# GpSimd's rows of indirect transfers wait at every third for a result of TensorE to be taken

**Profile.** The page is one execution under the profiler, slowest core; times in us unless marked ns, Lnnn a source line. Parts: engine busy times, 40 slices in busy tenths (PEclk is TensorE's granted clock), DMA queues, the critical chain, the costliest instruction groups (busy, mean ns, idle before and its releaser), DMA issues.

```text
span 774.9 us, 13116 instructions
## 1 busy us (share of the span) xinstructions
PE 639.5 (83%) x3647; PEld 491.0 (63%) x3647; DVE 448.9 (58%) x1882; ACT 329.3 (42%) x1038; POOL 367.6 (47%) x377
## 2 busy tenths in 40 slices
PE   4451799999989999856987779999998865989996
PEld 4441798886767658756987654466663754456674
DVE  6621356696899987522444331567753875166774
ACT  2220355757866534322543200545532741074551
POOL 0466346345312273455445546266662246445676
PEclk9665899999999989878999759999999997899999
DMA  9651466335103113434677211634397011454330
GB/s 306 230 173 53 118 194 200 112 92 187 48 1 80 45 43 106 127 112 143 174 211 244 69 32 60 186 90 127 94 260 193 17 33 48 116 150 168 98 98 13
DMA packets 85879, 93.95 MB, mean 121 GB/s; under 512 B 12152, under 2 KB 65307, under 8 KB 85552
## 3 DMA queue, kind: packets, MB, share of 16 engines
q1 hardware_dynamic: 73648, 74.23, 33.0%
q0 software_dynamic: 10880, 15.07, 5.8%
q10 hardware_dynamic: 1280, 3.81, 1.5%
HBM read 64.18 MB, written 33.76 MB: 126 GB/s over the span
## 4 chain that ended last, share of the span: by engine, by line
PE 57%; DVE 14%; issue 9%; another core or an unknown queue 9%; POOL 3%; DMA 3%; ACT 3%; ACTq 1%; DVEq 0%; SPq 0%; POOLq 0%
PE ps L901 9%; PE ps L829 8%; PE ps L894 8%; PE ps L821 7%; PE ps L921 6%; PE ps L843 3%; PE ps L876 2%; PE ps L736 2%; PE ps L869 2%; PE ps L778 2%; PE ps L884 2%; PE ps L908 2%; PE ps L811 1%; ACT ht L1499 1%
## 5 line engine op out<-in xcount | busy, mean ns | idle before, releaser
L1606 POOL DMA_INDIRECT xs<-X,IDX x128 | 125.1, 977 | 144.6 <-issue 69.9
L1499 ACT ACTIVATE ht<-ps,CL 128x128 f32<-128x128 f32 x336 | 93.4, 377 | 138.5 <-PE ps L821 59.4
L1610 POOL DMA_INDIRECT y<-yt,xi x84 | 83.4, 993 | 109.6 <-DVE yt L1242 98.6
L829 PE MATMUL ps<-W,ht 128*128 (+1 forms) x672 | 95.6, 296 | 13.8 <-ACT ht L1499 7.3
L829 PEld LDWEIGHTS ps<-W,ht 128*128 128x128 f32 x672 | 88.2, 208 | 20.3 <-issue 19.8
L821 PE MATMUL ps<-xt,w1s 128*128 128x128 f32 x672 | 90.1, 287 | 7.2 <-DVE xt L1236 3.4
L821 PEld LDWEIGHTS ps<-xt,w1s 128*128 128x128 f32 x672 | 84.5, 201 | 9.9 <-issue 4.5
L921 PE MATMUL ps<-MT,KC 128*128 128x512 f32 x136 | 66.0, 641 | 8.6 <-remote 5.5
L1236 DVE COPY xt<-ps 128x128 f32<-128x128 f32 x84 | 24.1, 287 | 76.7 <-issue 36.5
L811 PE MATMUL ps<-KC,xh 128*128 128x128 f32 x84 | 25.2, 300 | 40.1 <-issue 17.3
L921 PEld LDWEIGHTS ps<-MT,KC 128*128 128x128 f32 x136 | 26.8, 204 | 41.5 <-issue 30.3
(11 more groups left out here) (214 smaller groups left out, 1316.2 us busy)
## 6 DMA issues: line engine op xcount, KB each, us to landing
w1s<-in_w SPq DMA_DIRECT2D x84, 256.0 KB
W<-in_w1x SPq DMA_DIRECT2D x17, 512.0 KB
wx<-in_w1x SPq DMA_DIRECT2D x15, 512.0 KB
X<-y SPq DMA_DIRECT2D x24, 256.0 KB, 4.6
xs<-ZX SPq DMA_DIRECT2D x32, 185.0 KB
xi<-xs SPq DMA_DIRECT2D x84, 66.0 KB
x<-xs SPq DMA_DIRECT2D x22, 148.0 KB
X<-in_x SPq DMA_DIRECT2D x8, 264.0 KB, 6.9
```

The source lines that it names most:

```text
L829: r = e.matmul(ps[TILE_BANKS[i % len(TILE_BANKS)]][:, 0:P], HT[i % NHT][:, c, :], W02[:, bass.ds(r0 * F + c * P, P)], start=(c == 0), stop ...
L1499: r = e.activation(HT[i % NHT][:, c, :], ps[TILE_BANKS[i % len(TILE_BANKS)]][:, c * P:(c + 1) * P], ACT.Gelu, bias=CL[:, bass.ds(r0 * 4 + ...
L1606: return e.indirect_dma_start(dst, bass.IndirectOffsetOnAxis(ap=IDX[:, n:n + 1], axis=0), X[:, n, 0:w], None, bounds_check=hi, oob_is_err= ...
L1610: return e.indirect_dma_start(dst, bass.IndirectOffsetOnAxis(ap=ix, axis=0), src, None, bounds_check=hi_home, oob_is_err=False, engine_sem ...
```

**Starting point.**

| what | value |
|---|---|
| time, median of 3 runs | 773.45 us (764.64 to 776.19) |
| the profiled execution: its time, its span | 776.5 us, 774.9 us |
| TensorE busy | 639.5 us, 83% |
| VectorE busy | 448.9 us, 58% |
| ScalarE busy | 329.3 us, 42% |
| GpSimd busy | 367.6 us, 47%, of it 125.1 us in 128 `send`s and 83.4 us in 84 `home`s |
| chain that ended last | PE 57%, DVE 14%, issue 9%, another core or an unknown queue 9% |

**Computes.**

```python
x = L0_attn_hidden_states                                  # (16, 256, 128)
x = x + 0.5 * _L0_ffn_ref(_layernorm(x), wr, br, w1, b1, w2, b2)      # each token to one of 8 experts
x = x + _L0_attn_ref(_layernorm(x), ...)                   # conv, cumulative means, gelu
x = x + 0.5 * _L0_ffn_ref(_layernorm(x), wr, br, w1, b1, w2, b2)
x = x + 0.5 * _L1_ffn_ref(_layernorm(x), gate_w, w1, w2)   # 16 experts, capacity 320 tokens
x = x + _L1_attn_ref(_layernorm(x), ...)                   # recurrence along the sequence
x = x + 0.5 * _L1_ffn_ref(_layernorm(x), gate_w, w1, w2)
```

**Modification.** GpSimd's list gets 50 steps `pace.i`, each a wait for a semaphore that VectorE or ScalarE raises when it has read a given result of TensorE out of PSUM: `pcopy`, `tgelu`, `agelu`, `erela` are ScalarE's; `plog`, `tn`, `tx`, `ty`, `q1`, `q3`, `erelv`, `eout`, `rscan`, `rout` mostly VectorE's. They stand behind every third transfer of most rows. The order of every other step, on every engine, is the same.

```diff
+PACE = [
+    ("pcopy", 6),
+    ("plog", 6),
+    ("tn", 5),
+    ("tgelu", 1),
+    ("ty", 1),
+    ("tx", 5),
+    ("tx", 8),
+    ("tgelu", 8),
...
+    ("pcopy", 18),
+    ("q3", 6),
+    ("pcopy", 21),
+    ("q3", 10),
+    ("q3", 14),
+    ("q3", 16),
...
     "pool": """
-send.0 send.1 send.2 send.3 send.4 send.5 send.6 send.7 send.8 send.9 send.10 send.11 send.12 send.13 send.14 send.15 send.16 send.17 send.18 send.19
...
+send.0 send.1 send.2 pace.0 send.3 send.4 send.5 pace.1 send.6 send.7 send.8 send.9 send.10 pace.2 send.11 send.12 send.13 pace.3 send.14 send.15
+send.16 pace.4 send.17 send.18 send.19 pace.5 send.20 send.21 send.22 pace.6 send.23 send.24 send.25 pace.7 send.26 send.27 send.28 send.29 send.30
...
+home.77 send.64 pace.23 send.65 send.66 send.67 pace.24 home.78 home.79 home.80 pace.25 home.81 home.82 home.83 pace.26 send.68 send.69 send.70 pace.27
+send.71 send.72 send.73 pace.28 send.74 send.75 send.76 pace.29 send.77 send.78 send.79 pace.30 send.80 send.81 send.82 pace.31 send.83 send.84 send.85
+send.86 send.87 send.88 send.89 send.90 send.91 send.92 send.93 send.94 send.95 epow.0 epow.1 epow.2 epow.3 epow.4 epow.5 ehome.0 ehome.1 epow.6
...
             for stage, i in ORDER["pool"]:
-                if stage == "ppow":
+                if stage == "pace":
+                    POOL.wait_ge(sem(PACE[i][0]), PACE[i][1])
+                elif stage == "ppow":
```

More of the change, by code:

```diff
@@ L97 @@
 RG_SUM = E0 * len(RG_NAMES)
+PACE = [
[7 more added lines that the diff above has]
+    ("tgelu", 8),
+    ("tx", 9),
+    ("ty", 26),
+    ("agelu", 22),
+    ("plog", 10),
+    ("tx", 46),
+    ("ty", 45),
+    ("tn", 52),
+    ("tgelu", 51),
+    ("tn", 57),
+    ("tn", 58),
+    ("tgelu", 56),
+    ("ty", 56),
+    ("tn", 63),
+    ("tx", 63),
+    ("ty", 62),
+    ("tx", 82),
+    ("ty", 80),
+    ("tgelu", 83),
+    ("pcopy", 18),
[4 more added lines that the diff above has]
+    ("q3", 16),
+    ("enorm", 8),
+    ("enorm", 12),
+    ("erelv", 27),
+    ("erela", 31),
+    ("eout", 32),
+    ("rout", 3),
+    ("q1", 77),
+    ("rscan", 12),
+    ("q1", 91),
+    ("rscan", 16),
+    ("pcopy", 30),
+    ("q3", 32),
+    ("erela", 37),
+    ("eout", 42),
+    ("eout", 58),
+    ("erela", 63),
+    ("erelv", 64),
+    ("eout", 64),
+]
 WARM = [
@@ L298 @@
     "pool": """
-send.0 send.1 send.2 send.3 send.4 send.5 send.6 send.7 send.8 send.9 send.10 send.11 send.12 send.13 send.14 send.15 send.16 send.17 send.18 send.19
-send.20 send.21 send.22 send.23 send.24 send.25 send.26 send.27 send.28 send.29 send.30 send.31 home.0 home.1 home.2 home.3 home.4 home.5 home.6 home.7
-home.8 home.9 home.10 home.11 home.12 home.13 home.14 home.15 home.16 home.17 home.18 home.19 apow1.0 home.20 home.21 apow1.1 home.22 home.23 home.24
-home.25 home.26 home.27 home.28 apow2.0 apow2.1 home.29 home.30 home.31 home.32 home.33 home.34 home.35 home.36 apow3.0 home.37 home.38 apow3.1 home.39
@@ L303 @@
[L303 to L314, removed]
@@ L315 @@
-ehome.26 epow.31 ehome.27 ehome.28 ehome.29 ehome.30 ehome.31""",
+send.0 send.1 send.2 pace.0 send.3 send.4 send.5 pace.1 send.6 send.7 send.8 send.9 send.10 pace.2 send.11 send.12 send.13 pace.3 send.14 send.15
+send.16 pace.4 send.17 send.18 send.19 pace.5 send.20 send.21 send.22 pace.6 send.23 send.24 send.25 pace.7 send.26 send.27 send.28 send.29 send.30
+send.31 home.0 home.1 home.2 home.3 home.4 pace.8 home.5 home.6 home.7 home.8 home.9 home.10 home.11 home.12 home.13 home.14 home.15 home.16 home.17
@@ new lines @@
+home.18 home.19 apow1.0 home.20 home.21 apow1.1 home.22 home.23 home.24 pace.9 home.25 home.26 home.27 home.28 apow2.0 apow2.1 home.29 home.30 home.31
+home.32 home.33 home.34 home.35 home.36 apow3.0 home.37 home.38 apow3.1 home.39 home.40 apow1.2 apow1.3 apow1.4 apow1.5 apow2.2 apow1.6 apow1.7 apow2.3
+apow3.2 apow2.4 apow2.5 apow3.3 apow2.6 ppow.0 apow2.7 apow3.4 apow3.5 send.32 send.33 send.34 apow3.6 send.35 send.36 send.37 pace.10 send.38 send.39
+ppow.1 send.40 send.41 send.42 pace.11 send.43 apow3.7 send.44 send.45 send.46 ppow.2 send.47 ppow.3 send.48 send.49 send.50 pace.12 send.51 home.41
@@ new lines @@
+home.42 pace.13 home.43 home.44 send.52 send.53 home.45 pace.14 home.46 home.47 send.54 pace.15 send.55 send.56 send.57 pace.16 home.48 home.49 send.58
+pace.17 home.50 home.51 send.59 pace.18 send.60 home.52 send.61 pace.19 send.62 send.63 home.53 pace.20 home.54 home.55 home.56 pace.21 home.57 home.58
+home.59 pace.22 home.60 home.61 home.62 home.63 home.64 home.65 home.66 home.67 home.68 home.69 home.70 home.71 home.72 home.73 home.74 home.75 home.76
+home.77 send.64 pace.23 send.65 send.66 send.67 pace.24 home.78 home.79 home.80 pace.25 home.81 home.82 home.83 pace.26 send.68 send.69 send.70 pace.27
@@ new lines @@
+send.71 send.72 send.73 pace.28 send.74 send.75 send.76 pace.29 send.77 send.78 send.79 pace.30 send.80 send.81 send.82 pace.31 send.83 send.84 send.85
+send.86 send.87 send.88 send.89 send.90 send.91 send.92 send.93 send.94 send.95 epow.0 epow.1 epow.2 epow.3 epow.4 epow.5 ehome.0 ehome.1 epow.6
+ehome.2 epow.7 ehome.3 pace.32 ehome.4 epow.8 ehome.5 epow.9 ehome.6 epow.10 epow.11 ehome.7 pace.33 ehome.8 epow.12 epow.13 ehome.9 epow.14 ehome.10
+pace.34 ehome.11 epow.15 ehome.12 pace.35 ehome.13 ehome.14 pace.36 ehome.15 send.96 send.97 send.98 pace.37 send.99 send.100 send.101 send.102 pace.38
@@ new lines @@
+send.103 send.104 send.105 pace.39 send.106 send.107 send.108 send.109 send.110 pace.40 send.111 send.112 send.113 pace.41 send.114 send.115 send.116
+send.117 send.118 pace.42 send.119 send.120 send.121 pace.43 send.122 send.123 send.124 send.125 send.126 send.127 epow.16 epow.17 epow.18 epow.19
+epow.20 epow.21 ehome.16 pace.44 ehome.17 epow.22 ehome.18 epow.23 ehome.19 pace.45 ehome.20 epow.24 ehome.21 epow.25 epow.26 ehome.22 epow.27 ehome.23
+epow.28 ehome.24 epow.29 ehome.25 epow.30 ehome.26 epow.31 ehome.27 pace.46 ehome.28 pace.47 ehome.29 pace.48 ehome.30 pace.49 ehome.31""",
```

**Predicted.** Where the change acts, it took no engine's work to bound the kernel, but standstills during GpSimd's transfer rows. Terms of 10, 8, 9 and 5 us made 32 us, from 773 to about 742 us, between 718 and 768 us.

**Outcome.** New time over old: 0.9743, so faster.

The changed kernel takes 754.61 us (median of 10 runs, 745.8 to 763.04) where the kernel before takes 772.63 us (10 runs beside it): a ratio of 0.9743, 95% interval 0.969 to 0.9795. The ratio leaves disturbed executions out, which the medians contain. The profiled execution took 750.65 us, with a span of 749.0 us.

The account below looks back on a forecast made before the run.

Parts of the forecast that it names:

- The main cause: During GpSimd's long rows of transfers, signals from TensorE reach VectorE and ScalarE late, so engines stand still until the row ends.
- A wait after three transfers would let them through: In GpSimd's rows: a wait after three transfers lets TensorE's late signals through and cuts the standstills; 32 us in all.
- First row: First long row of transfers: the 17.62 us standstill shrinks, but its last transfers wait for first-group tiles; 10 us counted.
- Near 450 us: Around 450 us GpSimd idles 9.34 us for a held-up routing result, which bounds the gain; 8 us counted.
- Near 335 us and the like: Standstill pieces near 335 us and others like it, to be cut by the waits; 9 us counted.
- Recurrent block and last feed-forward: Gain from the waits in the recurrent block and the last feed-forward; 5 us counted.
- The way to the other side: Rows do not cause the standstill; each of 50 waits delays transfers some 0.3 us; about 788 us; slower by over 2%: 0.08.

**Why the prediction was right, and where its sizes were off.**

It said that the standstills of TensorE, VectorE and ScalarE come from GpSimd's unbroken rows of transfers, by signals of TensorE that arrive late, and that waits after three transfers would cut them: 742 us, faster. Measured were 754.61 us against 772.63 us, ratio 0.9743 (0.969 to 0.9795), inside the range of 718 to 768 us and the way that was forecast. The gain, 18 us between the medians, is well short of the 31 us forecast, so the mechanism was right and the sizes were not.

**The main cause held.** While GpSimd issues indirect transfers back to back, many of the semaphores that TensorE raises come late (in the kernel before, 44 of 87 recorded ones came over 0.5 us late behind the second transfer of a row); a pause of 0.94 us between transfers lets them through, whether or not it waits for a result. Three measurements show it. With the 50 waits replaced by 50 operations of GpSimd of 0.74 us, which wait for nobody, the kernel took 748.66 us against 776.4 us (ratio 0.9615, interval 0.9517 to 0.9712), and VectorE went on 0.83 us after such a pause had begun. With 50 fills of 0.13 us it took 781.53 against 777.68 us (1.0023): a gap of 0.31 us is too short, one of 0.94 us is enough. And a row of 12 extra transfers whose indices were all out of bounds, so that no data were written, put off GpSimd's next real transfer in the recurrent block by 10.5 us; with the data written it was 10.4 us. Of these, 2.3 and 1.7 us are TensorE's lower granted clock at the block's start. What on the chip holds the signals was not found.

**"A wait after three transfers would let them through" was right only for waits that are still open.** Of the 50, 25 had been met when GpSimd came to them and left a gap of at most 0.36 us, hardly more than the 0.31 us that did not help. In the first row (32 tiles of the first feed-forward) nine transfers went out in one go, from 44.15 to 55.35 us, and VectorE stood for 5.82 us and ScalarE, until 57.38 us, for 10.01 us. That fits that operations that wait for nothing gained no less: each one is a pause.

**The sum was 32 us (773 less 32 is 741, written as about 742); the two profiled executions differ by 25.9 us, the medians by 18.0 us.** The execution profiled before lies 3.9 us above its median and the one after 4.0 us below, so the terms below, read from that pair, are together 7.9 us too large. The bounds beside them are from further traces: those with the code of the kernel before in the stretch, and a second one of the changed kernel.

- First row: 10 us counted, 4.0 us measured up to the second feed-forward's first transfer (243.3 to 249.6 us in four traces without the waits, 241.9 and 243.0 us with them). This is the term that was mis-sized most. At the ninth result home the kernel was 7.6 us ahead, at the twentieth 6.2 us. The waits that were open kept GpSimd for 2.34, 3.26, 2.92 and 1.53 us, and the row's last transfer started at 76.60 us instead of 71.10 us. The loss between the twentieth result and the second feed-forward was not followed up.
- Near 450 us, the first routing of the 16 experts: 8 counted, bounded by GpSimd's idle 9.34 us; 9.3 us measured (66.9 to 68.9 us in three traces without the waits, 59.6 and 61.0 us with them).
- Near 335 us and the like: 9 counted, 10.2 us measured over the second feed-forward (164.8 to 167.3 us in four traces without, 156.7 and 157.1 us with).
- Recurrent block and last feed-forward: 5 counted, 2.5 us measured from the 16 experts' first result home to the last one (268.4 and 269.6 us in two traces without, 266.0 and 268.9 us with, so it may be less). 10 of the 18 waits there had been met.

**The way to the other side,** that each wait would only delay transfers by some 0.3 us, did not happen: a wait that has been met leaves the gap as it was, 0.30 us.

**A single wait is worth little.** With only the wait that took 2.40 us near 430 us, the kernel took 774.55 against 776.4 us (0.9986, interval 0.9939 to 1.0033). The wait then lasted 6.25 us, as the held-back work had to be done in it. The gain of the changed kernel comes from many waits together; which of them are needed was not tried one by one.

**What to carry to other kernels.**

Where engines stand still for nothing that the profile shows ("issue", "remote") and go on as soon as GpSimd's row of indirect transfers ends, put pauses into the row; by this kernel a pause of 0.94 us after every third transfer is enough, and 0.31 us is not. A wait makes a pause only if it is still open, so by these runs a small operation of GpSimd's own is the surer choice where GpSimd has time for it. Judge such a row by what it holds up, not by its own busy time or its bytes.

**What the runs showed of the hardware that was not expected.**

- The held-back signal is late at TensorE itself too: in the changed kernel its own step at 427.43 us and VectorE's at 427.41 us waited for the same semaphore, of a product that ended at 425.28 us by the profile.
- Transfers that move nothing hold the signals back as much as those that write 12 times 128 rows of 528 bytes: 7.91 and 7.60 us of ScalarE's idle time with 12 extra transfers of either kind.
- Only TensorE's signals were seen to be held: within a row a result of ScalarE reached TensorE in 0.15 us. The trace also records when semaphores are raised. In the kernel before, 87 recorded ones of TensorE belong to matmuls that end behind the second transfer of a row; 44 of them were raised over 0.5 us after the computed end of the latest such matmul of their semaphore, the other 43 within 0.05 us. VectorE's 89 and ScalarE's 23 in such rows were all raised within 0.05 us of their ends.
- So an unbroken row does not hold every signal of TensorE: some come at once, some within the row after 2 us or more, others only at its end. In the kernel before, in the row that starts at 461.23 us, VectorE goes on 0.03 us after TensorE's product of 464.27 us ended:

```profile
463.78 0.97 POOL L1606 DMA_INDIRECT xs<-X,IDX  x1 [0.30 <-issue]
464.27 0.20 PE L805 MATMUL ps<-qin,ONE 128*128 128x64 bf16 x1
464.50 0.23 DVE L1209 TENSOR_TENSOR qu<-ps,qoh 128x64 f32<-128x64 f32 x1 [1.49 <-PE ps L805]
465.06 0.97 POOL L1606 DMA_INDIRECT xs<-X,IDX  x1 [0.30 <-issue]
```

- What on the chip holds the signals, whether the products themselves are late with them, and what decides which one passes, was not tried and stays open; so does the length of the shortest pause that is enough, between 0.31 and 0.94 us.
